# K and Q groups of the first head placed between the chunks of the first V

## The edit

The groups K0, Q0, K1, Q1, K2, K3 (block numbers) of head 0 no longer follow the sixteenth V chunk. K0 and Q0 come after V chunk 3, K1 and Q1 after chunk 7, K2 after chunk 11 and K3 after chunk 15. VectorE's copies of them move into its loop over the chunks, behind the copy of the low-rank products of the same chunk. Because an uneven number of groups lies between them, V chunks from 12 on use the other bank, and the waits for a free bank follow from that.

```diff
+    if h == -1:
+        return [("K", 0, 0), ("Q", 0, 0), ("K", 0, 1), ("Q", 0, 1), ("K", 0, 2), ("K", 0, 3)]
...
+BETWEEN = {3: (0, 2), 7: (2, 4), 11: (4, 5), 15: (5, 6)}
+
+BANK_FROM_V = {0: 2, 1: 3, 2: 6, 3: 7, 4: 10, 5: 14, 6: 15}
+
+BANK_FROM_GROUP = {4: 0, 5: 1, 8: 2, 9: 3, 13: 4}
...
+        def vbank(tc):
+            return fbank(tc if tc < 12 else tc + 1)
...
         # VectorE
             for tc in range(NT + 2):
                 if tc < NT:
                     stats(tc)
                 if 1 <= tc <= NT:
                     xn_half(tc - 1)
                 if 2 <= tc < NTC + 2:
                     ar_copy(tc - 2)
+                for k in range(*BETWEEN.get(tc - 2, (0, 0))):
+                    evict(-1, k)
...
-            for k in range(len(FILL[-1])):
-                evict(-1, k)
...
         # ScalarE
-                s.copy(v_s[0][:, tc * NB:(tc + 1) * NB], fbank(tc)).then_inc(v_ev, 1)
+                s.copy(v_s[0][:, tc * NB:(tc + 1) * NB], vbank(tc)).then_inc(v_ev, 1)
...
         # TensorE
-                if tc >= 2:
-                    t.wait_ge(v_ev, tc - 1)
-                    if own:
-                        t.wait_ge(ar_ev, tc - 1)
+                if tc in BANK_FROM_GROUP:
+                    t.wait_ge(f_ev, BANK_FROM_GROUP[tc] + 1)
+                elif tc >= 2:
+                    t.wait_ge(v_ev, (tc if tc == 12 else tc - 1))
+                if tc >= 2 and own:
+                    t.wait_ge(ar_ev, tc - 1)
...
-                            if n == 0:
-                                t.wait_ge(v_ev, NT - 1)
-                            elif n == 1:
-                                t.wait_ge(v_ev, NT)
+                            if n in BANK_FROM_V:
+                                t.wait_ge(v_ev, BANK_FROM_V[n] + 1)
                             else:
                                 t.wait_ge(f_ev, n - 1)
...
             for tc in range(NT + 1):
                 if tc < NT:
                     transposes(tc)
                 if tc >= 1:
                     v_first(tc - 1)
+                lo, hi = BETWEEN.get(tc - 1, (0, 0))
+                fill(-1, ND * lo, ND * hi)
-            fill(-1, 0, total(-1))
             scores(0)
             scores(1)
```

More of the change, by code:

```diff
@@ L297, in ar_copy, with evict @@
                               AV[:, (tc % 2) * NB:(tc % 2) * NB + AW]).then_inc(ar_ev, 1)
+            def evict(h, k):
+                n = FIRST[h] + k
+                kind, a, b = FILL[h][k]
+                src = fbank(n)
+                v.wait_ge(f_mm, n + 1)
+                if kind == "K":
+                    v.tensor_copy(k_s[a % 2][:, b * NB:(b + 1) * NB], src).then_inc(f_ev, 1)
+                elif kind == "Q":
+                    v.tensor_copy(q_s[a % 2][:, b * NB:(b + 1) * NB], src).then_inc(f_ev, 1)
+                elif kind == "V":
+                    v.tensor_copy(v_s[a % 2][:, b * NB:(b + 1) * NB], src).then_inc(f_ev, 1)
+                elif kind == "T":
+                    v.tensor_scalar(hm_s, FB16[:, (n % 2) * 1024:(n % 2 + 1) * 1024], 2.0, None,
+                                    ALU.mult).then_inc(f_ev, 1)
+                else:
+                    y = xr_s[slot(a)][:, b * NB:(b + 1) * NB]
+                    v.wait_ge(ld_xr[slot(a)], 16)
+                    v.wait_ge(ld_bb, 16)
+                    v.scalar_tensor_tensor(y, src, bb_s[:, a:a + 1], y, ALU.add, ALU.add).then_inc(f_ev, 1)
             for tc in range(NT + 2):
@@ L332, in route @@
                                     ALU.mult).then_inc(hmt_ok, 1)
[L334 to L352, removed]
             def normalise(h):
@@ L492, in v_first @@
                     lhs = xn(c)[:, tc * 128:(tc + 1) * 128]
-                    m = t.matmul(fbank(tc), lhsT=lhs, rhs=wv_s[:, c * NB:(c + 1) * NB], start=(c == 0), stop=(c == ND - 1))
+                    m = t.matmul(vbank(tc), lhsT=lhs, rhs=wv_s[:, c * NB:(c + 1) * NB], start=(c == 0), stop=(c == ND - 1))
                     if c == ND - 1:
@@ L502, in v_first @@
                             m.then_inc(ar_mm, 1)
[L504 to L509, removed]
             def fill(h, lo, hi):
@@ L590, in sums @@
                 m.then_inc(sum_mm, 1)
-            fill(-1, 0, total(-1))
+            t.wait_ge(ld_eye, 16)
+            for tc in range(NT + 1):
+                if tc < NT:
+                    transposes(tc)
+                if tc >= 1:
+                    v_first(tc - 1)
+                lo, hi = BETWEEN.get(tc - 1, (0, 0))
+                fill(-1, ND * lo, ND * hi)
             scores(0)
```

## The computation

```python
xn = _layernorm(x)                          # x: 4 x 2048 x 2048, f32
# attention, 16 heads of 128
q, k, v = xn @ Wq.T, xn @ Wk.T, xn @ Wv.T
probs = softmax(einsum('bhqd,bhkd->bhqk', q, k) * 128 ** -0.5)
attn = einsum('bhqk,bhkd->bhqd', probs, v).reshape(B, S, 2048) @ Wo.T
# feed-forward: one linear layer and a routed low-rank term (8 experts, rank 16)
idx = argmax(softmax(xn @ router_W.T))
hid = einsum('bsd,erd->bser', xn, A) * onehot(idx)[..., None]
ffn = xn @ W_base.T + b_base + einsum('bser,eor->bso', hid, Bw) * 2.0
return x + attn + ffn
```

## The kernel as it stood

| quantity | value |
|---|---|
| profiled execution, device time | 1099.6 us |
| its span, slowest core (cores 1094.9 to 1098.0) | 1098.0 us |
| TensorE busy | 1036.1 us (94%) |
| VectorE busy | 363.7 us (33%) |
| ScalarE busy | 386.7 us (35%) |
| TensorE's share of the chain that ended last | 92% |
| TensorE busy in each 10 us from 60 to 130 us | 7.68, 9.95, 8.01, 8.06, 9.13, 9.60, 9.95 us |
| granted clock in the same stretches | 1.00, 0.83, 1.00, 1.00, 1.00, 1.00, 1.00 |
| first K matmul of the six groups starts | 132.92 us |
| share of the DMA engines busy, 110 to 130 us | 0.09, 0.01 |

### Profiler output for the unedited kernel

The page is one execution under the profiler, slowest core; times in us unless marked ns, Lnnn a source line. Parts: engine busy times, 40 slices in busy tenths (PEclk is TensorE's granted clock), DMA queues, the critical chain, the costliest instruction groups (busy, mean ns, idle before and its releaser), DMA issues.

```text
span 1098.0 us, 13995 instructions; the slowest of 8 cores (1094.9 to 1098.0 us)
## 1 busy us (share of the span) xinstructions
PE 1036.1 (94%) x4964; PEld 482.4 (44%) x5064; DVE 363.7 (33%) x576; ACT 386.7 (35%) x369; POOL 43.7 (4%) x86
## 2 busy tenths in 40 slices
PE   1488999999999999999999999999999999999998
PEld 1254444444444444444444444444444444444443
DVE  3146325333333433333343333333444421110111
ACT  3257515334433543333354334334555520000000
POOL 2000010000000000000000000000000000000000
PEclk9989999999999999999999999999999999999999
DMA  9955024120201422020242202027200745666621
GB/s 214 226 176 179 14 42 81 33 39 1 39 16 32 69 39 39 1 39 1 39 78 39 39 1 39 1 39 154 39 1 1 116 113 129 151 153 153 134 58 68
DMA packets 21522, 77.53 MB, mean 71 GB/s; under 512 B 2768, under 2 KB 2768, under 8 KB 19408
## 3 DMA queue, kind: packets, MB, share of 16 engines
q0 software_dynamic: 11808, 43.03, 22.9%
q1 hardware_dynamic: 5040, 25.21, 7.1%
q10 hardware_dynamic: 4608, 8.39, 2.1%
HBM read 111.26 MB, written 8.39 MB: 109 GB/s over the span
## 4 chain that ended last, share of the span: by engine, by line
PE 92%; DMA 3%; ACT 2%; issue 1%; DVE 1%; POOL 0%; ACTq 0%; DVEq 0%; POOLq 0%
PE FB L537 20%; PE FB L543 15%; PE FB L540 10%; PE AV L580 10%; PE SC L564 10%; PE SC L629 5%; PE FB L629 5%; PE FB L620 4%; PE FB L493 4%; PE SC L620 4%; DMA v<-ar 3%; PE FB L549 2%; PE SC L475 1%; DVE st_s L281 1%; ACT v L419 1%
## 5 line engine op out<-in xcount | busy, mean ns | idle before, releaser
L451 ACT ACTIVATE p<-SC,cst_s 128x1024 bf16<-128x1024 f32 x256 | 284.5, 1114 | 391.2 <-PE SC L564 350.5
L537 PE MATMUL FB<-xn_s,wk 128*128 128x512 bf16 x1000 | 236.4, 379 | 1.9 <-DVE v L344 0.6
L543 PE MATMUL FB<-wv_s,xn_s 128*128 128x512 bf16 x756 | 178.7, 379 | 0.6
L379 DVE TENSOR_TENSOR sum<-sum,p 128x1024 bf16<-128x1024 bf16 x224 | 154.0, 688 | 41.0 <-ACT p L451 31.2
L580 PE MATMUL AV<-p,v 128*128 128x512 bf16 x502 | 150.1, 379 | 4.3 <-ACT p L451 3.8
L537 PEld LDWEIGHTS FB<-xn_s,wk 128*128 128x128 bf16 x1024 | 100.2, 98 | 121.2 <-issue 0.7
L564 PE MATMUL SC<-q,k 128*128 128x512 bf16 x503 | 150.1, 379 | 1.4 <-DVE q L342 0.9
L540 PE MATMUL FB<-xn_s,wq 128*128 128x512 bf16 x500 | 123.4, 379 | 0.7
L543 PEld LDWEIGHTS FB<-wv_s,xn_s 128*128 128x128 bf16 x768 | 75.1, 98 | 90.6
L340 DVE CAST k<-FB 128x512 bf16<-128x512 f32 x64 | 44.3, 692 | 176.4 <-PE FB L537 176.4
L344 DVE CAST v<-FB 128x512 bf16<-128x512 f32 x48 | 33.2, 692 | 147.2 <-PE FB L543 147.2
(11 more groups left out here) (75 smaller groups left out, 605.8 us busy)
## 6 DMA issues: line engine op xcount, KB each, us to landing
attn_s<-x SPq DMA_DIRECT2D x16, 1024.0 KB, 6.9
wv_s<-wv POOLq DMA_DIRECT2D x16, 512.0 KB, 14.9
wk<-wk POOLq DMA_DIRECT2D x16, 512.0 KB, 6.2
wq<-wq POOLq DMA_DIRECT2D x16, 512.0 KB, 8.2
v<-xr SPq DMA_DIRECT2D x16, 512.0 KB, 4.9
y<-v ACTq DMA_DIRECT2D x32, 256.0 KB, 2.9
wv_s<-wb POOLq DMA_DIRECT2D x10, 512.0 KB, 7.0
wv_s<-wo POOLq DMA_DIRECT2D x6, 512.0 KB, 9.3
```

Of the source, the lines that this page charges most:

```text
L379: v.tensor_add(sum_s[h % 2], sum_s[h % 2], p_s[n % NP]).then_inc(p_sum, 1)
L451: s.activation(p_s[n % NP], SC[n % 2], AF.Exp, bias=cst_s[:, 2:3], scale=SCALE).then_inc(p_ex, 1)
L537: m = t.matmul(fbank(n), lhsT=wk_s[a % 2][:, c * DH:(c + 1) * DH], rhs=xn(c)[:, b * NB:(b + 1) * NB], start=(c == 0), stop=(c == ND - 1))
L543: m = t.matmul(fbank(n), lhsT=xn(c)[:, b * 128:(b + 1) * 128], rhs=wv_s[:, c * NB:(c + 1) * NB], start=(c == 0), stop=(c == ND - 1))
```

## On the chip

The kernel now needs 0.55% more time.

The changed kernel took 1105.06 us against 1098.8 us before, medians of five runs each (the 1099.91 us given above is the median of the first three runs before). Two of the five runs of the changed kernel (1261.13 and 1271.77 us, with one die at a granted clock of 0.849 to 0.875), one of the five before (1170.95 us) and two of the four of one kernel of the experiments were in a slower state of the chip, and all ranges, ratios and comparisons leave them out. The others lie at 1104.28 to 1105.06 us and at 1097.81 to 1099.91 us. The ratio is 1.0055 with a 95% interval of 1.0036 to 1.0075: slower by about 6 us, clear of the noise and far inside 2%.

What follows compares the result with a forecast made beforehand. The prediction took TensorE to bound the kernel, with unchanged work. Waits among the chunks of about 10.8 us in place of 7.6 added 3 us, giving 1102.5 us, with a range of 1096 to 1107 us.

Steps and rivals of the forecast that it cites:

- the mechanism of the waits: VectorE's loop: group copies precede the statistics of chunks 6, 10 and 14, so their transposes start 7.7 us after the groups.
- the sum: TensorE's waits among the chunks: about 10.8 us in place of 7.6, so 3 us more.
- TensorE does the same work, so only its idle time counts.: TensorE, whole kernel: the same 96 matmuls of K and Q, only earlier; only idle time among the chunks can be gained.
- The main cause: VectorE's loop: group copies ahead of the statistics of chunks 6, 10, 14, which start about 0.8 us after the groups end.
- New waits of 2.2, 3.2 and 3.2 us at chunks 6, 10 and 14: TensorE before those chunks' transposes: 7.7 us until they can start, against 5.5, 4.5 and 4.5 us of work.
- one of 2.2 us that stays at chunk 8: TensorE at chunk 8: a wait of 2.2 us remains, counted in the 10.8 us after the change.
- The term for what was there before, 7.6 us: TensorE from 60 to 130 us before the change: 7.6 us idle, mostly in waits like the one of 2.21 us.
- the case for a faster kernel: TensorE among the chunks: cheaper copy delay, all idle time absorbed and the clock staying up give at most 7.6 us.
- The strongest way to the other side, 1092 us: TensorE among the chunks: copies delay less, inserted groups absorb all idle time, clock stays up; at most 7.6 us gained.

## Looking back

### Why the prediction was right

The forecast was 1102.5 us in a range of 1096 to 1107 us, slightly slower; the kernel took 1105.06 us, 6.3 us more than before where 3 were forecast. The direction and the mechanism of the waits held, but the sum lacked a term, TensorE's lower clock, that is nearly as large as the one it had. That the result still lies in the range owes something to luck: the range reached 4.5 us above the forecast, and the missing term took 2.3 to 3 us of that.

- **TensorE does the same work, so only its idle time counts.** This held for the work, not for the clock at which it runs (see below). VectorE and ScalarE were busy for the same time, and the whole difference arises before the first scores: from there to the end every core took 943.3 to 943.5 us in both kernels, while from the transposes of chunk 2 (chunks count from 0) to the first scores took 105.0 us before and 110.4 us after, in the mean of the cores.
- **The main cause: VectorE copies each group out of PSUM ahead of the next chunk's statistics, and its program stands still until the group ends.** In the changed kernel VectorE idles 5.48 us at 134 us, copies K, and starts the statistics of chunk 14 only then; the centred chunk needs 6.5 us more, and TensorE waits 3.22 us. With the groups left where they are on TensorE and the copies alone put behind the statistics, the kernel took 1092.01 us in place of 1105.06 us (and of 1099.18 us for the kernel before), and the waits for centred chunks after 60 us fell from 10.6 to 1.9 us. Thus the place of the groups is good by 7 us, and the order of the copies turned that into a loss of 6. The Trainium skill says in "Trainium Architecture — The Big Picture", section "Inside one NeuronCore", that every engine has its own instruction stream and that they synchronise only through semaphores. The trace agrees: the statistics of chunk 14 stood behind one unmet wait for 5.48 us. That they could have run by then shows in the kernel with the copies behind the statistics: there they started at 119.91, ahead of the start of the K group at 121.78.
- **New waits of 2.2, 3.2 and 3.2 us at chunks 6, 10 and 14, one of 2.2 us that stays at chunk 8.** They measured 2.28, 3.22, 3.22 and 1.89 us, 10.6 us against the 10.8 us forecast. The term for what was there before, 7.6 us, was all idle time from 60 to 130 us; the waits for centred chunks alone are 7.2 us. So the change in waits was 3.4 us and not 3. With the K group after chunk 11 moved to the end, its wait of 3.22 us at chunk 14 was gone and one of 0.31 us at chunk 13 had come in; that kernel took 1100.45 and 1101.92 us.
- **The step that failed: the sum stopped at the waits** ("about 10.8 us in place of 7.6, so 3 us more"). The price of the lower clock that can follow a wait was put at nothing, although the table before showed a granted clock of 0.83 from 70 to 80 us, right behind the wait of 2.21 us; the clock was named only in the case for a faster kernel. After the change the eight cores had 19 periods of about 3.4 us at 1.2 GHz, before 7, and one costs 1.6 us on the core that has it: 2.3 us of the mean difference of 5.4 us. Over all comparable executions (13 before, three after) the shortfall of the mean granted clock, times the span, gives an estimated 3 us of a 6.1 us longer mean span. The slowest core is what is timed, and its span grew by 5.5 us in the profiled executions: 4.6 us in this stretch, from 106.8 us (two periods) to 111.4 us (three), and 0.7 us because its transposes of chunk 2 started later (48.67 against 47.93). The Trainium skill, "TensorE: Matmul & The Clock Gate", section "Terms", gives the penalty of throttled time as that time multiplied by one minus the clock ratio. By that rule 3.4 us at half the clock cost an estimated 1.7 us; the cores' measured difference of 1.6 us agrees.
- **The strongest way to the other side, 1092 us, if the copies cost less delay and the groups absorb all the idle time.** This did not happen here. The kernel with the copies behind the statistics reached that time, 1092.01 us, but not by that sum: 5.3 us of its gain are waits (7.2 to 1.9 us), one wait of 1.89 us stayed, and most of the rest are low-clock periods, one on the eight cores in place of 7.

That the order of the copies makes the waits is shown by an experiment. That longer waits bring the clock down is read from counts over cores and executions; no kernel was run that changes the clock alone, and why the same wait is followed by a low clock on some cores and not on others stays open.

### What to carry to other kernels

When matmuls are moved into the gaps of a pipeline, move their PSUM copies separately: each engine carries out its program in order, and a copy that waits for the moved work holds back whatever stands behind it. Work out for the copying engine what is ready at that point, put it ahead of the copy, and check only that the copy still ends before its bank is needed. Then price every wait of TensorE that is left or made with the low-clock period that can follow it, here 1.6 us on a core beside waits of 2 to 3 us.

### What the runs showed that was not expected

Whether the granted clock falls around a wait differs from core to core, and longer waits drew it down more often. The counts are from one profiled execution of each kernel, eight cores each:

| wait of TensorE | where | cores that fell to 1.2 GHz around it |
|---|---|---|
| 3.2 us | changed kernel, chunk 10; the same wait with the K group after chunk 11 moved to the end | 8 of 8; 8 of 8 |
| 3.2 us | changed kernel, chunk 14 | 4 of 8 |
| 2.8 us | the pair K0 and Q0 alone between the chunks, all other groups at the end, chunk 10 | 4 of 8 |
| 2.3 us | chunk 6 in these three kernels, in the order named | 5, 3 and 3 of 8 |
| 2.2 to 2.3 us | before, chunk 5 | 3 of 8 |
| 1.9 to 2.0 us | chunk 3, in all five kernels | 9 of 40 |
| 1.9 us | the later waits of this length, in all five kernels | none of 48 |

So the length of the wait does not decide alone: equal waits at chunks 10 and 14 differ, and so do those at chunk 3 and later ones.

The sum of the waits does not tell the price. With the K group after chunk 11 moved to the end the waits for centred chunks were 0.5 us longer in sum than before (7.7 against 7.2 us) but had one of 3.22 us among them; with the pair alone they were 0.2 us shorter but had one of 2.83 us. By the shortfall of the mean granted clock, times the span, over all comparable executions, the clock cost a core an estimated 3.2 us (two executions) and 2.8 us (ten), against 1.3 us before (13), 4.5 us in the changed kernel (three) and 0.8 us with the copies behind the statistics (four). In these runs nearly the same idle time cost more clock when it was cut into fewer, longer waits.
